# Reordering the end of the wide attention stage and the place of a weight unit in the stage behind it

## The chip, the cores and the metric

The kernel runs on the eight cores of one Trainium2 chip, two batches of the sixteen on each core, with no traffic between cores. The metric is the device time in microseconds of the slowest core, as the median of several runs. Lower is better.

## What is computed

Two post-norm decoder layers on x of 16 x 256 x 128, with a context of 16 x 1601 x 128. All is float32 at the interface:

```python
x = _layernorm(x + _L0_attn_ref(x, ...))          # rope attention, 16 heads of 8
x = _layernorm(x + _L0_xattn_ref(x, ctx, ...))    # wide attention: 16 heads of 64 against 1601 keys
x = _layernorm(x + _L0_ffn_ref(x, weight, disha)) # x @ weight.T + pooled @ disha
x = _layernorm(x + _L1_attn_ref(x, ...))          # chunked attention, 16 heads of 8, 256 keys
x = _layernorm(x + _L1_xattn_ref(x, ctx, ...))    # cross attention, 16 heads of 8, 1601 keys
x = _layernorm(x + _L1_ffn_ref(x, ...))           # router and 8 experts, 128 -> 512 -> 128
```

An attention is softmax(q k / sqrt(d)) v followed by an output product and a bias (the cross attention has neither). The change lies at the end of the second and third line (the wide attention's output product, its layer norm, the small product and its layer norm) and at the beginning of the fourth.

## The kernel before, in words

Each attention is one block, and all engines meet at the end of a block before the next begins. Inside a block each engine has its own instruction stream, written from one list of small **units**. Every engine walks the same list and issues its part of each unit, so the list sets the order on TensorE, ScalarE, VectorE and GpSimd alike. Nothing is reordered on the chip: an engine that waits in one unit holds all units behind it. On VectorE a list may pass through `delayed`, which pulls the row maxima forward past other units. A planner (`BankPlan`) gives units in turn one of three shared PSUM banks, and a unit's matmuls wait until the bank's use before has been released. Scores have two banks of their own, transposed scores another two (2 and 3, `psB`), the weighed sum one.

**The wide stage** (`wide_attention`) goes over two batches and eight head pairs a batch. For a pair it makes scores, takes row maxima on VectorE, recomputes the scores transposed (`scoresT`, L1476 and L1477), exponentiates them on ScalarE (L1597) and weighs the values (L1489). The row sums of the exponentials are added up by GpSimd (`sums`, L1646), in the last two pairs partly by VectorE (L1753). Behind the last pair stands `post`, written out by hand for the end of the second batch. Its units:

- `EA` 0 and 1: the output product of seven of the eight pairs, one half of the rows each (L1521)
- `FG`: the last pair's row sums over partitions by a matmul with ones (L1502), reciprocal (L1708), product with the weighed values into `ON` (L1710). `ON` lies in the second half of the buffer `QZ` ("queries_apart" in the trace)
- `EB`: the eighth pair added to both halves (L1526), bias (L1721), residual, layer norm statistics (L142, L145, L147). GpSimd takes the root (`root`, L1651), and `EN` normalizes into x (L1735)
- `FT`, `FW`, `FN`: transpose of x (L1533), the small product (L1540), its residual (L1729), statistics, root and normalization
- `first` 0 to 3 and `turn`: the first row maxima of the chunked attention (matmuls L809, maxima L832, the last small steps L840 and L843, the transpose L818, and its addition to the queries, L852)
- `v[0]` to `v[3]`: the chunked attention's values, two units that make them (64 small matmuls L627, a bias on VectorE L728) and two that transpose them (L633, L652)

GpSimd, once done with the sums, clears the values buffer for a later stage by `set_values` (L181, a drain, L183 for the ones). It takes the first root, waits for the seven-pair products, clears the second half of `QZ` (L1671) and takes the second root.

**The chunked stage** (`attention8` with `kind == "chunked"`) has eight rounds (two batches, four head groups). Beside its own work it makes the cross attention's keys and values from the context ("beside" units of `cross_context`). The first of these is the weight unit `W`, on VectorE alone. It waits for five loads that the block begins with (L455), scales a bias (L500), casts two weights to float16 (L502) and subtracts to get the low parts (L505). Every cross key unit's matmuls (L469) wait for it. In `attention8.units` this unit stands at the end of the first round (`cut_late`). The first round on VectorE: four row maxima, one more, `MT` 0 (the addition of the maxima to the queries, L852), then maxima, `Q` 0, `Q` 1, a maximum, `K` 0, `K` 1 (two VectorE steps each, L737 and L741, and one of GpSimd, L684 or L688), `W`. A `K` unit's VectorE part waits until GpSimd has taken the unit two before. The second round begins with the first cross key unit, a row maximum, `MT` 1, a row maximum and `V` 0 (L627, L728).

Of the kernel before, what the change touches and what calls it, by code (L numbers as in the profile page):

```python
# [15 lines left out]
ALU = mybir.AluOpType  # L16
# [6 lines left out]
QT = S // 128  # L23
# [85 lines left out]
def delayed(us):  # L109

    us = list(us)
    for i in range(len(us) - 1, 0, -1):
        if us[i][0] == "A" and us[i - 1][0] != "A":
            us[i - 1:i + 1] = us[i], us[i - 1]
    return us
# [60 lines left out]


def set_values(k, pool, b):

    VA = k.values[:].rearrange("k (b t h s) -> k b t h s", b=2, t=CKT, h=H)  # L180
    k.nc.gpsimd.memset(VA[:, b], 0.0)  # L181
    pool.drain()
    k.nc.gpsimd.memset(VA[:, b, :, :, DH:DH + 1], 1.0).then_inc(k.values_set, 1)  # L183

# [687 lines left out]
def attention8(k, kind, w, made, rows, beside=None, also=None, prologue_made=False, first_made=False, following=None):  # L872
# [29 lines left out]
    def units(b, g, ahead=False):  # L902
# [16 lines left out]
        cut_late = chunked and first and g == 0  # L919
        u = (delayed(u) if ahead else u) + besides[1] if cut_late else mixed(delayed(u) if ahead else u, besides[1 + b * NG + g])  # L920
        if also and last and g == 3:
# [361 lines left out]
def wide_attention(k, w, made, later, later_rows):  # L1283
# [25 lines left out]
    besides = {5: others[:1], 6: others[1:3], 7: others[3:5]}  # L1309
    NO_BANK = ("EN", "FN", "A", "first", "EB")  # L1310

# [21 lines left out]
    def bank_uses(b, us):  # L1333
# [3 lines left out]
    chunks, v = [("first", ch) for ch in range(later_rows.CA)], others[5:]  # L1337
    post = ([("EA", 0), ("EA", 1), v[0], v[1], ("FG", 0)] + chunks[:2] + [("EB",)] + chunks[2:] + [("EN",), ("turn", "chunked", ("MT", 3))]
            + [("FT",), v[2], ("FW",), v[3], ("FN",)])
    post_banks = (0, 1, 2, 2, 2, 2, 0, 1, 2, 0)  # L1340
    banks = (0, 1, 2)
# [38 lines left out]
    with ExitStack() as cx:  # L1380
# [28 lines left out]

        w_ld, started, o_ready = sem("weights_loaded"), sem("started"), sem("output_ready")  # L1410
        s_full, s_free = sem("scores_full"), sem("scores_maxed")
# [6 lines left out]
        with nc.Block() as block:  # L1418
# [25 lines left out]
            def _(pe):  # L1444
# [49 lines left out]
                def end(b, G, u):  # L1494
# [19 lines left out]
                    elif u[0] == "EA":  # L1514
                        pe.wait_ge(w_ld, 16 * len(loads))
                        begin(pe, b, u)
                        t = u[1]
                        for p in range(NP - 1):
                            if t == 0 and p == 0:
                                pe.wait_ge(o_ready, NB * NP - 1)  # L1520
                            last = nc.tensor.matmul(M(b, u)[:, 0:128], ON[:, p, t * 128:t * 128 + 128], wo[:, p, :],  # L1521
                                                    start=(p == 0), stop=False, skip_group_check=True)
                    elif u[0] == "EB":
                        pe.wait_ge(o_ready, NB * NP)
                        for t in range(QT):
                            nc.tensor.matmul(M(b, ("EA", t))[:, 0:128], ON[:, NP - 1, t * 128:t * 128 + 128], wo[:, NP - 1, :],  # L1526
                                             start=False, stop=True, skip_group_check=True).then_inc(filled(b, ("EA", t)), 1)
                    elif u[0] == "FT":
# [103 lines left out]
            def _(pool):  # L1632
# [33 lines left out]
                pool.wait_ge(pv_done, NB * NP * KT)  # L1666
                set_values(k, pool, 0)
                root(NB * 2 - 1)
                for t in range(QT):
                    take(pool, NB, ("EA", t))  # L1670
                nc.gpsimd.memset(k.QZ[:, 1], 0.0).then_inc(k.apart_set, 1)  # L1671
                root(NB * 2)

            @block.vector
            def _(dve):
# [28 lines left out]
                def end(b, be, G, gp, u):  # L1704
# [7 lines left out]
                    elif u[0] in ("EW", "EB"):  # L1712
# [5 lines left out]
                        else:  # L1718
                            for t in range(QT):
                                take(dve, b, ("EA", t))  # L1720
                                nc.vector.tensor_tensor(y[:, t], M(b, ("EA", t))[:, 0:128], bo[:, t],  # L1721
                                                        ALU.add).then_inc(freed(b, ("EA", t)), 1)
                        dve.drain()
# [601 lines left out]
```

## Time and profile before

| | us |
|---|---|
| median of 3 runs | 880.13 (879.96 to 880.64) |
| the profiled execution | 879.32 |
| span of its slowest core, core 0 | 877.5 |
| spans of the other seven cores | 872.6 to 876.6 |
| TensorE busy on core 0 | 738.4 (84%) |
| VectorE busy | 647.1 (74%) |
| ScalarE busy | 481.6 (55%) |
| GpSimd busy | 411.2 (47%) |

The span runs from the first to the last instruction of a core, and the device time holds 1.8 us more around it. Shares of the whole span are averages over six stages. The stages around the change are about 100 us of wide attention before 532.5 us, and the chunked attention from there to about 606 us. Times in the rows are us from the start of the span. A row of a timeline has its start, its length, engine, line, operation, output and inputs, and in brackets how long the engine sat idle before it and what released it.

### The profile page before, as it was taken

To read this page: it belongs to the slowest core of one execution; us is meant where nothing else is said; L and a number is where in the kernel's file an instruction comes from. 1 tells how busy PE (TensorE), PEld (TensorE's weight loads), DVE (VectorE), ACT (ScalarE), POOL (GpSimd) and SP (SyncE) were. 2 spreads that over 40 slices of the span, in tenths; PEclk is the share of its full clock that TensorE was granted. 3 is DMA by queue.
4 is the path that set the end of the run, shared out by engine and by line. 5 is a ranking of instruction groups with operands and counts; after the bars stand their busy time and mean duration, and the time that the engine had idled before them with its cause. 6 is when DMAs were issued, how large, how long until landed. Compare 5 with 4: busy or idle time off the path is not lost. (4 is left out here: it accounts for less than half of the span.)

```text
span 877.5 us, 16124 instructions; the slowest of 8 cores (872.6 to 877.5 us)
## 1 busy us (share of the span) xinstructions
PE 738.4 (84%) x5684; PEld 362.2 (41%) x5684; DVE 647.1 (74%) x1359; ACT 481.6 (55%) x910; POOL 411.2 (47%) x357
## 2 busy tenths in 40 slices
PE   1677885888889999999879957597799999999896
PEld 1333331444445555655545644343233333332443
DVE  2666867788888888788877865677887888883445
ACT  1244671345556666566544402393177777767785
POOL 4712440566666666576667761441212234310363
PEclk9989995899999999999999976699699999999998
DMA  6010103000000000000000001100010002100000
GB/s 180 12 41 6 30 1 111 1 20 20 20 20 19 20 20 20 21 19 20 20 20 19 15 2 38 26 1 10 4 34 29 28 5 70 51 1 1 1 1 12
DMA packets 20045, 21.69 MB, mean 25 GB/s; under 512 B 5076, under 2 KB 14038, under 8 KB 19966
## 3 DMA queue, kind: packets, MB, share of 16 engines
q1 hardware_dynamic: 18048, 18.81, 7.9%
q10 hardware_dynamic: 1918, 1.87, 0.8%
q8 instruction: 45, 0.74, 0.3%
q14 instruction: 34, 0.28, 0.1%
HBM read 12.27 MB, written 0.26 MB: 14 GB/s over the span
## 5 line engine op out<-in xcount | busy, mean ns | idle before, releaser
L1646 POOL TENSOR_TENSOR wide_acc<-wide_acc,exps 128x512 f32<-128x512 f32 (+1 forms) x164 | 209.6, 1278 | 88.6 <-ACT exps L1597 76.1
L1128 ACT ACTIVATE exps<-banks 128x512 f32<-128x512 f32 (+1 forms) x272 | 154.2, 599 | 99.1 <-PE banks L1027 97.2
L1597 ACT ACTIVATE exps<-banks 128x512 f32<-128x512 f32 (+1 forms) x208 | 122.3, 597 | 118.2 <-PE banks L1477 107.9
L1683 DVE TENSOR_REDUCE wide_mpart<-banks 128x1 f32<-128x400 f32 (+1 forms) x256 | 138.2, 572 | 47.7 <-PE banks L1455 36.1
L829 DVE TENSOR_REDUCE cross_mpart<-banks 128x1 f32<-128x400 f32 (+1 forms) x256 | 132.5, 569 | 26.5 <-PE banks L805 22.6
L1489 PE MATMUL banks<-exps,values 128*64 128x256 f32 (+1 forms) x832 | 111.9, 393 | 0.0
L1455 PE MATMUL banks<-keys,wide_Q 128*128 128x400 f16 (+1 forms) x256 | 84.8, 354 | 31.7 <-DVE wide_mpart L1683 23.4
L1476 PE MATMUL banks<-wide_Q,keys 128*128 128x256 f16 (+1 forms) x416 | 103.1, 276 | 0.7 <-DVEq L1702 0.7
L1477 PE MATMUL banks<-wide_Q,wide_whole 128*128 128x256 f16 (+1 forms) x416 | 102.8, 275 | 0.0
L805 PE MATMUL banks<-keys,queries_apart 128*128 128x400 f16 (+1 forms) x256 | 82.6, 357 | 9.7 <-DVE cross_mpart L829 7.6
L319 ACT ACTIVATE keys<-banks 64x512 f16<-64x512 f32 (+1 forms) x128 | 64.0, 500 | 46.5 <-PE banks L291 45.2
L1027 PE MATMUL banks<-queries_apart,keys 128*128 128x512 f16 (+1 forms) x208 | 79.3, 389 | 6.1 <-ACT exps L1128 2.3
L343 DVE TENSOR_TENSOR keys<-banks,keys 64x512 f16<-64x512 f32 (+1 forms) x128 | 73.5, 574 | 13.7 <-ACTq L320 9.8
L494 POOL TENSOR_TENSOR keys<-cross_raw,cross_hi 128x512 f16<-128x512 f32 (+1 forms) x32 | 30.2, 945 | 96.7 <-ACT cross_hi L487 96.5
L1040 PE MATMUL banks<-exps,values 128*32 128x256 f32 (+1 forms) x832 | 67.7, 398 | 0.0
L1489 PEld LDWEIGHTS banks<-exps,values 128*64 128x64 f32 (+1 forms) x832 | 51.4, 137 | 36.7 <-issue 18.7
L1455 PEld LDWEIGHTS banks<-keys,wide_Q 128*128 128x128 f16 x256 | 23.5, 98 | 85.6 <-DVE wide_mpart L1683 57.0
L300 PE MATMUL banks<-wide_wv_parts,contextT 128*128 128x512 f16 (+1 forms) x156 | 44.2, 395 | 10.2 <-DVEq L1219 3.3
L805 PEld LDWEIGHTS banks<-keys,queries_apart 128*128 128x128 f16 x256 | 22.8, 99 | 65.4 <-DVE cross_mpart L829 51.4
L1476 PEld LDWEIGHTS banks<-wide_Q,keys 128*128 128x128 f16 (+1 forms) x416 | 41.4, 100 | 19.0 <-ACT exps L1597 3.5
L1477 PEld LDWEIGHTS banks<-wide_Q,wide_whole 128*128 128x128 f16 (+1 forms) x416 | 41.5, 100 | 16.1 <-issue 0.5
L323 ACT ACTIVATE values<-banks 128x512 f32<-128x512 f32 (+1 forms) x52 | 30.9, 596 | 29.0 <-PE banks L300 28.7
(243 smaller groups left out, 1138.2 us busy)
## 6 DMA issues: line engine op xcount, KB each, us to landing
wide_whole<-keys SPq DMA_DIRECT2D x32, 200.1 KB, 3.1
moe_whole<-in_moe_w SPq DMA_DIRECT2D x16, 256.0 KB, 3.0
wide_whole<-in_ctx ACTq DMA_DIRECT2D x1, 768.0 KB
wide_whole<-in_ctx SPq DMA_DIRECT2D x1, 768.0 KB
wide_whole<-in_wide_wk ACTq DMA_DIRECT2D x1, 512.0 KB, 5.7
wide_whole<-in_wide_wv ACTq DMA_DIRECT2D x1, 512.0 KB, 8.1
queries_apart<-room SPq DMA_DIRECT2D x32, 16.0 KB, 1.8
room<-in_wide_wq SPq DMA_DIRECT2D x1, 512.0 KB, 3.4
```

Of the source, the lines that this page charges most:

```text
L343: nc.vector.tensor_tensor(K1[o, u[1] % 4, i, a:z], M(b, u)[r, 0:z - a], K1[r, u[1] % 4, i, a:z], ALU.subtract)
L805: last = nc.tensor.matmul(out[:, 0:z - a], QZ[:, par, 4 * g + j, t * 128:t * 128 + 128], KO[:, par, g, a:z], start=True, stop=True, skip_g ...
L829: nc.vector.tensor_reduce(mpart[:, t, j, part:part + 1], k.ps[:, score_banks[ch % AB], 0:cuts[part + 1] - cuts[part]], AX.X, ALU.max).then ...
L1027: nc.tensor.matmul(psB[0:kn[kt], i], KO[:, par, g, kt * 128:kt * 128 + kn[kt]], QZ[:, par, 4 * g + 2 * i:4 * g + 2 * i + 2, :], start=True ...
L1128: nc.scalar.activation(P[0:kn[kt], (g * STEPS + s) % 8].rearrange("p j q -> p (j q)"), psB[0:kn[kt], s % 2], ACT.Exp, scale=SCALE).then_in ...
L1455: nc.tensor.matmul(k.ps[:, SCORE_BANKS[ch % AB], 0:z - a], Q1[:, p % 4, i, t * 128:t * 128 + 128], K1[:, p % 4, i, a:z], start=True, stop= ...
L1476: nc.tensor.matmul(out, K1[:, p % 4, i, ks], Q1[:, p % 4, i, :], start=True, stop=False, skip_group_check=True)
L1477: last = nc.tensor.matmul(out, K2[:, p % 2, i, ks], Q2[:, p % 4, i, :], start=False, stop=True, skip_group_check=True)
L1489: last = nc.tensor.matmul(psO[i * DQ:(i + 1) * DQ, 0:S], V[0:kn[t], t, (2 * p + i) * DQ:(2 * p + i + 1) * DQ], P[0:kn[t], (p * KT + t) % 8 ...
L1597: nc.scalar.activation(P[0:kn[t], (p * KT + t) % 8].rearrange("k i q -> k (i q)"), psB[0:kn[t], (p * KT + t) % 2], ACT.Exp, scale=SCALE).t ...
L1646: nc.gpsimd.tensor_tensor(out[0:kn[t]], out[0:kn[t]], exps_of(p, t)[0:kn[t]], ALU.add).then_inc(p_summed, 1)
L1683: nc.vector.tensor_reduce(mpart[:, t, 1 - i, part:part + 1], k.ps[:, SCORE_BANKS[ch % AB], 0:cuts[part + 1] - cuts[part]], AX.X, ALU.max). ...
```

## The change

In `post` the last sums (`FG`) go between the two halves of the seven-pair product, one score chunk goes ahead of `EB`, and `EN` stands behind one more. The value units follow `EN`. `FW` goes ahead of `turn`, and the transposes of the values go behind it. The seven-pair product is written to the two transposed-score banks instead of two shared ones, with a semaphore of its own (`y_full`), and the shared banks are handed out anew. GpSimd clears eight of the thirteen key tiles of the values first and takes the first root. It clears the rest, the second half of `QZ` and sets the ones once x is normalized, and then takes the second root. In the chunked stage `W` goes right behind `MT` 0.

```diff
+def clear_values(k, b, first, end):
+    k.nc.gpsimd.memset(values_of(k)[:, b, first:end], 0.0)
+
+def set_ones(k, pool, b):
+    pool.drain()
+    k.nc.gpsimd.memset(values_of(k)[:, b, :, :, DH:DH + 1], 1.0).then_inc(k.values_set, 1)
...
-        u = (delayed(u) if ahead else u) + besides[1] if cut_late else mixed(delayed(u) if ahead else u, besides[1 + b * NG + g])
+        if cut_late:
+            u = delayed(u) if ahead else u
+            at = u.index(("MT", 0)) + 1
+            return u[:at] + besides[1] + u[at:]
+        u = mixed(delayed(u) if ahead else u, besides[1 + b * NG + g])
...
-    post = ([("EA", 0), ("EA", 1), v[0], v[1], ("FG", 0)] + chunks[:2] + [("EB",)] + chunks[2:] + [("EN",), ("turn", "chunked", ("MT", 3))]
-            + [("FT",), v[2], ("FW",), v[3], ("FN",)])
-    post_banks = (0, 1, 2, 2, 2, 2, 0, 1, 2, 0)
+    post = ([("EA", 0), ("FG", 0), ("EA", 1), chunks[0], ("EB",), chunks[1], ("EN",), v[0], chunks[2], v[1], ("FT",)] + chunks[3:]
+            + [("FW",), ("turn", "chunked", ("MT", 3)), v[2], v[3], ("FN",)])
+    post_banks = (2, 0, 1, 2, 0, 1, 2, 0)
...
                     elif u[0] == "EA":
                         pe.wait_ge(w_ld, 16 * len(loads))
-                        begin(pe, b, u)
+                        pe.wait_ge(e_done, NB * NP * KT)
...
-                            last = nc.tensor.matmul(M(b, u)[:, 0:128], ON[:, p, t * 128:t * 128 + 128], wo[:, p, :],
+                            last = nc.tensor.matmul(psB[:, t, 0:128], ON[:, p, t * 128:t * 128 + 128], wo[:, p, :],
...
-                            nc.tensor.matmul(M(b, ("EA", t))[:, 0:128], ON[:, NP - 1, t * 128:t * 128 + 128], wo[:, NP - 1, :],
-                                             start=False, stop=True, skip_group_check=True).then_inc(filled(b, ("EA", t)), 1)
+                            nc.tensor.matmul(psB[:, t, 0:128], ON[:, NP - 1, t * 128:t * 128 + 128], wo[:, NP - 1, :],
+                                             start=False, stop=True, skip_group_check=True).then_inc(y_full, 1)
...
                 pool.wait_ge(pv_done, NB * NP * KT)
-                set_values(k, pool, 0)
+                clear_values(k, 0, 0, 8)
                 root(NB * 2 - 1)
-                for t in range(QT):
-                    take(pool, NB, ("EA", t))
+                pool.wait_ge(x1_ready, NB)
+                pool.wait_ge(y_full, QT)
+                clear_values(k, 0, 8, KT)
                 nc.gpsimd.memset(k.QZ[:, 1], 0.0).then_inc(k.apart_set, 1)
+                set_ones(k, pool, 0)
                 root(NB * 2)
...
                             for t in range(QT):
-                                take(dve, b, ("EA", t))
-                                nc.vector.tensor_tensor(y[:, t], M(b, ("EA", t))[:, 0:128], bo[:, t],
-                                                        ALU.add).then_inc(freed(b, ("EA", t)), 1)
+                                dve.wait_ge(y_full, t + 1)
+                                nc.vector.tensor_tensor(y[:, t], psB[:, t, 0:128], bo[:, t], ALU.add)
```

## Rows read from the trace of the kernel before

**Rows 1.** Waits from 500 to 565 us: in total, times, longest (us).
```profile
PE banks L469 <- DVEq L506: 10.0, 1, 10.0
```

**Rows 2.** Timeline of the wide stage's end, all engines.
```profile
504.21 3.15 POOL L1646 TENSOR_TENSOR wide_acc<-wide_acc,exps 128x512 f32<-128x512 f32 x2 [0.24 <-ACT exps L1597]
...
505.98 3.39 PE L1521 MATMUL banks<-wide_wo,queries_apart 128*128 128x128 f32 x28
...
509.86 5.65 POOL L181 MEMSET values<- 128x6656 f32 x1 [0.15 <-issue]
510.47 1.02 DVE L728 TENSOR_TENSOR room<-banks,chunked_bv 128x512 f32<-128x512 f32 x1 [4.39 <-PE banks L627]
...
514.51 1.14 PE L1502 MATMUL banks<-keys,wide_ones 128*64 128x256 f32 x4
...
515.64 0.45 POOL L183 MEMSET values<- 128x208 f32 x1
515.76 1.76 DVE L1708 RECIPROCAL wide_rsum<-banks 128x256 f32<-128x256 f32 x1 [2.03 <-PE banks L1502]
...
518.13 1.23 PE L1526 MATMUL banks<-wide_wo,queries_apart 128*128 128x128 f32 x4 [1.51 <-DVEq L1711]
...
519.37 0.48 DVE L1721 TENSOR_TENSOR wide_y<-banks,wide_bo 128x128 f32<-128x128 f32 x2
...
522.24 3.51 POOL L1671 MEMSET queries_apart<- 128x4096 f16 x1
...
523.07 0.20 DVE L843 SCALAR_TENSOR_TENSOR minus_max<-chunked_mfull,minus_max 128x8 f16<-128x8 f32 x1
523.16 2.73 DVE L1735 TENSOR_SCALAR x<-wide_y,wide_mv,wide_rstd 128x128 f32<-128x128 f32 x2
...
529.46 0.42 DVE L1729 TENSOR_TENSOR wide_y<-banks,x 128x256 f32<-128x256 f32 x1 [2.26 <-PE banks L1540]
...
531.88 0.61 DVE L1735 TENSOR_SCALAR x<-wide_y,wide_mv,wide_rstd 128x128 f32<-128x128 f32 x2 [0.81 <-POOL wide_rstd L1651]
```

**Rows 3.** Windows: width, busy PE, PEld, DVE, ACT, POOL, clock, DMA, GB/s.
```profile
514.00:516.00 2.00, 2.00 (x11) 0.98 (x12) 0.24 (x1) 0.00 (x0) 1.88 (x2) 0.59 0.00 0
...
536.00:538.00 2.00, 0.65 (x6) 0.35 (x5) 1.19 (x4) 0.43 (x1) 0.00 (x0) 0.50 0.65 219
538.00:540.00 2.00, 2.00 (x23) 1.24 (x25) 1.45 (x5) 0.98 (x2) 0.00 (x0) 0.50 0.00 1
```

**Rows 4.** Line L1710: ns min/median/max, first and last start.
```profile
L1710 DVE TENSOR_TENSOR queries_apart<-wide_oT,wide_rsum x16: 424/764/1273, 192.8 to 517.6; 128x256 f32<-128x256 f32 x16
```

**Rows 5.** Timelines of the chunked stage's beginning, VectorE.
```profile
539.12 1.18 DVE L852 TENSOR_TENSOR queries_apart<-banks,queries_apart 32x256 f16<-32x256 f16 x4
...
542.92 0.69 DVE L832 TENSOR_REDUCE chunked_mfull<-banks 128x2 f32<-128x512 f32 x1 [1.82 <-PE banks L809]
...
551.01 0.74 DVE L741 SCALAR_TENSOR_TENSOR room<-banks,chunked_lo,chunked_bk_low 128x512 f16<-128x512 f32 x1
...
552.97 2.38 DVE L502 CAST cross_wv_parts<-cross_wv 128x128 f16<-128x128 f32 x1
...
556.04 0.28 DVE L505 TENSOR_TENSOR cross_wv_parts<-cross_wv,cross_wv_parts 128x128 f16<-128x128 f32 x1
558.48 0.69 DVE L832 TENSOR_REDUCE chunked_mfull<-banks 128x2 f32<-128x512 f32 x1 [2.15 <-PE banks L809]
...
563.59 0.69 DVE L832 TENSOR_REDUCE chunked_mfull<-banks 128x2 f32<-128x512 f32 x1 [1.20 <-PE banks L809]
```

**Rows 6.** The same stretch on GpSimd and on TensorE.
```profile
545.12 2.40 POOL L688 TENSOR_TENSOR room<-room 128x512 f16<-128x512 f32 x1 [13.28 <-DVEq L744]
...
552.94 2.33 POOL L684 TENSOR_TENSOR room<-room 128x512 f16<-128x512 f32 x1 [0.18 <-issue]
...
556.50 1.44 PE L469 MATMUL banks<-contextT,cross_wk_parts 128*128 128x512 f16 x3 [10.03 <-DVEq L506]
...
560.49 1.87 PE L627 MATMUL banks<-room 128*32 128x64 f32 x64
```

More of the change, by code:

```diff
@@ L175, in core_buffers, with values_of @@
     return k
+def values_of(k):
+    return k.values[:].rearrange("k (b t h s) -> k b t h s", b=2, t=CKT, h=H)
+def clear_values(k, b, first, end):
[3 more added lines that the diff above has]
+    k.nc.gpsimd.memset(values_of(k)[:, b, :, :, DH:DH + 1], 1.0).then_inc(k.values_set, 1)
 def set_values(k, pool, b):
[L180 to L183, printed above, removed]
+    clear_values(k, b, 0, CKT)
+    set_ones(k, pool, b)
 class Room:
@@ L1309, in wide_attention @@
     besides = {5: others[:1], 6: others[1:3], 7: others[3:5]}
-    NO_BANK = ("EN", "FN", "A", "first", "EB")
+    NO_BANK = ("EN", "FN", "A", "first", "EA", "EB")
     def units(p, b):
@@ L1408, in wide_attention @@
         rstd = sb("rstd", [128, QT])
-        w_ld, started, o_ready = sem("weights_loaded"), sem("started"), sem("output_ready")
+        w_ld, started, o_ready, y_full = sem("weights_loaded"), sem("started"), sem("output_ready"), sem("output_product_full")
         s_full, s_free = sem("scores_full"), sem("scores_maxed")
```

## The prediction

> **What bounds the kernel here.** The shares of the whole span say little: TensorE is busy most of it, but both edits lie where it stands still. I read three views. First the waits from 500 to 565 us: TensorE's longest stop is 10.0 us, once, in front of the first cross key product (L469), and what ends it is VectorE's drain behind the weight unit W [rows 1]. Then the timeline of the wide stage's end: from the last exponentials to the block's last instruction at 531.88 + 0.61 = 532.49, no engine is full. It is a chain: seven-pair product, value unit 0, its bias, value unit 1, its bias (a second 1.02 us), and only then the last sums, ending at 514.51 + 1.14 = 515.65, then reciprocal, EB, layer norm, FT, FW, layer norm. Both value units and the last sums share one bank, so each waits for the one before. Inside it one normalization takes 2.73 us where the later one takes 0.61, exactly beside GpSimd's clearing of QZ (522.24 to 525.75) [rows 2]. Last the timelines of the chunked stage's first two rounds, for part 2. All engines meet between the two blocks, so what each part gives back adds up.
>
> **Part 1, the wide stage's end.** Times are on the clock of the trace before.
>
> The 14 of 28 instructions of EA 0 take half of 3.39 us: 505.98 to about 507.6. FG needs GpSimd's last sum, done at 504.21 + 3.15 = 507.36, so it starts at 507.6 at once. The last four of its eight instructions took 1.14 us, in a stretch with a mean granted clock of 0.59: it fell there from the upper level (2.4 GHz) to the lower (1.2 GHz), after TensorE had stood waiting for the value units' biases [rows 2, 3]. With TensorE busy without break from 505.98 I take 1.1, an estimate from EA's spacing of 0.12 us for half the columns, clock at the upper level. FG ends at 508.7, 6.9 us earlier, and the reciprocal starts at 508.8. From its start to EB's start was 518.13 - 515.76 = 2.37 us, so EB starts at 511.2. TensorE meanwhile does EA 1 and score chunk 0, whose operand is ready (GpSimd is past it at 509.86). VectorE must take chunk 0's maxima (0.69) first, so the bias step starts at 511.9. From that step to the end of the root was 522.24 - 519.37 = 2.87 us, so the root is done at 514.8. With a further 0.69 for chunk 1 beside the root and 0.61 for the normalization, x is ready at about 515.7. It was 523.16 + 2.73 = 525.9, so this point comes 10.2 us earlier [rows 2].
>
> Unknown here: L1710 and the residual addition, with two SBUF inputs each, now run beside the clearing of the values' first part (8 of 13 tiles of 5.65 us: 3.48 us, 509.86 to 513.3). The trace has L1710 from 0.424 to 1.273 us, none of them beside a clearing [rows 4]. Below: 0.43. Above: it waits out the clearing, from 510.6 to 513.3, which is 2.7 us more. I take 0.43, since on the row where a clearing held VectorE back the stalled instruction was a TENSOR_SCALAR, while L728 beside the same clearing kept 1.02 us [rows 2].
> The Trainium skill (SBUF — State Buffer, Practical consequences) says that a VectorE instruction with two SBUF inputs contends with a GpSimd instruction that reads SBUF, not with one that only writes it; by that rule the value 0.43 holds and the sum stays, without it the sum loses 2.7 us.
>
> From 515.7 two queues run side by side. **GpSimd**: rest of the values 5/13 of 5.65 = 2.17, QZ 3.51, ones 0.45 and about 0.2 of gaps, so free at 522.0; a root takes 0.8, done at 522.8. **VectorE**: V0 1.02, chunk 2 0.69, V1 1.02, chunk 3 0.69, the steps up to the maxima 0.5 (from a maximum's end to L843's at 523.27), FW's addition and statistics 1.6 (529.46 to 531.88 less the 0.81 idle), add of the maxima 1.2 as at L852, normalization 0.6, and some 0.6 of gaps: 7.9 us, so 523.6. The root is wanted at 521.5 and comes at 522.8, behind the addition of the maxima, which ends at about the same time [rows 2, 5]. FW's variance step is a TENSOR_SCALAR like L1735 and can stand behind the clearing until 522.0: 0 to 0.5 us more. TensorE is under this: FW's product is done by 519.2 even at the lower clock. The transposes of the values end 1 us before VectorE. The block ends at about 523.8 instead of 532.49. The gain is 8.7; with 0.1 for ends not met, **8.6**. Bounds: 5.9 (both two-input steps held) and 9.2. The new banks for EA cost nothing: the last exponentials that they wait for are also what the last weighing waits for. SP issues nothing in this part.
>
> **Part 2, W behind MT 0.** VectorE gets to W at 539.12 + 1.18 = 540.3. Its five loads are in by then: DMA moved 219 GB/s from 536 to 538 us and 1 GB/s in the next two [rows 3]. Before, W took from the end of K1's part at 551.75 to 556.32, 4.6 us, of which most is waiting for GpSimd: the second cast (2.38) ends with GpSimd's L684 (552.94 to 555.27). From there to the end is 1.05 us; with the parts ahead I estimate 1.5 alone. At 540.3 GpSimd is idle, so W ends at 541.9. VectorE then takes one maximum (0.69) and meets the one at 542.92, before which it sat idle for 1.82. So W costs nothing in its new place; at its old length it would cost 2 us. What is queued behind it (a maximum, Q0) keeps its time [rows 5, 6].
>
> TensorE no longer waits for W from 556.50 - 10.03 = 546.5 on. The next things late: the bank of the first cross key unit (Q1's), MT 1's bank (K0's), and last value unit V0's bank, K1's, which VectorE frees at 551.01 + 0.74 = 551.75, held itself by GpSimd, which takes one such unit after the other from 545.12 on (four of 2.3 to 2.4 us). V0's matmuls started at 560.49; now at 551.85, 8.6 us earlier. VectorE then has two maxima and MT 1 to catch up (2.6 us, to 554.4), where the third maximum stood at 563.59: 9.2 earlier, if TensorE is at its upper clock; at the lower one V0 alone is 1.87 us and that maximum comes at 555.8, 7.8 earlier [rows 5, 6]. GpSimd's chain (to 555.27) then stands in front of the cross keys, 4 us before it did, and it sits idle later on. I take **8.5**, bounds 6.4 (as for the first maximum, 558.48 to 552.1) and 9.2.
>
> **Sum.** 8.6 + 8.5 = 17.1. The profiled execution took 879.32 (span 877.5 and 1.8 around it), 0.8 below the median of 880.13. It becomes 862.2, the median 863.0.
>
> **Rivals.**
> - *Only the clearing hurts.* If L1710 and what follows stand behind the clearing, part 1 gives 5.9: 865.7. For: 2.73 us at L1735. Against: L728 beside the same clearing. Chance 0.12.
> - *GpSimd in place of W.* It is busy from 545.12 to 555.27 almost without a break [rows 6]. If TensorE's restart hangs on it and not on W, part 2 gives 556.5 - 555.4 = 1.1: 870.4. For: both ended within 1.2 us of each other. Against: the key units' matmuls wait for W and a bank alone, and the scores of that round for operands of the round before. Chance 0.07.
> - *More.* TensorE still has the lower clock from 536 to 540 us. If the denser end keeps it up into the next block, half of its dense stretch there (2.0 us of 538 to 540, more behind it) comes back, some 1.5 us [rows 3]: 861.5 down to 860.3 with the upper bounds. Chance 0.1.
> - *Slower.* VectorE stands in W for its loads, with the maxima and Q0 behind it, and TensorE and GpSimd behind those. Each us that the loads land after 541 costs one. It decides only beyond 17 us, 20 us after they did before: above 882. Against: they landed by 538. Chance 0.02.
> - *The change does not do it*: a chain I haven't seen holds the block's end and the second round. About 880. Chance 0.02.
>
> **Numbers.** What I forecast has 0.67. The likeliest time is 863.0. The range takes in the bounds of both parts: 880.13 - 9.2 - 9.2 - 1.0 for part of the clock is 860.7; 880.13 - 5.9 - 6.4 is 867.8. About 0.2% (1.8 us) is what can be told from no change. Every case but the last two is faster by more than that.
>
> **What would show it.** L1502's last eight at 507.6; EB's L1526 at 511.2; L1735 at 515 with two of 0.3 us; L1710 at 0.43 (or ending with the clearing); the block's end at 523.8; the roots' second start right behind L183. In the chunked block, on its own clock, W at 7.5 us lasting 1.5, no stop of TensorE over 3 us in front of L469, V0 about 8.6 us earlier. Wrong if TensorE stops as long at another line, if the clearing stretches VectorE's steps, or if the second round starts early and the block's end doesn't.

## The result and the profile after

The changed kernel takes 866.59 us (median of 4 runs) against 880.38 us for the kernel before on the same chip (4 runs): 0.9835 of it, 95% interval 0.9818 to 0.9852. That is 13.8 us faster, inside the range of 860.7 to 867.8, and 3.3 us less than the 17.1 of the sum. In some executions one die shows a lower granted clock and the whole takes longer: the ratios, here and below, leave them out, the medians do not. The profiled execution took 866.56 us. Its page begins:

```profile
span 864.8 us, 16125 instructions; the slowest of 8 cores (860.0 to 864.8 us)
## 1 busy us (share of the span) xinstructions
PE 738.3 (85%) x5684; PEld 360.5 (42%) x5684; DVE 641.0 (74%) x1359; ACT 481.7 (56%) x910; POOL 412.4 (48%) x358
```

TensorE has the same work, and VectorE's busy time is 6 us shorter. Some 5 of these were no work: the normalization beside the clearing of QZ takes 0.60 us instead of 2.73, and W's instructions, which stood behind GpSimd's, fill 1.6 us instead of 4.4.

The timeline of the wide stage's end, core 7, answers to [rows 2]. Lines have moved: L1535 is the seven-pair product (L1521 before), L1516 the last sums, L1724 the reciprocal, L1726 the product into `ON` (L1710), L1540 `EB`, L1750 the normalization (L1735), L183 the zeros, L188 the ones, L1686 QZ, L1744 the residual of `FW`.

```profile
505.00 1.83 PE L1535 MATMUL banks<-wide_wo,queries_apart 128*128 128x128 f32 x14
506.75 0.66 PE L1516 MATMUL banks<-wide_acc,wide_ones 128*64 128x256 f32 x4
507.97 1.76 DVE L1724 RECIPROCAL wide_rsum<-banks 128x256 f32<-128x256 f32 x1 [2.91 <-PE banks L1516]
508.82 3.52 POOL L183 MEMSET values<- 128x4096 f32 x1 [0.15 <-issue]
509.81 0.43 DVE L1726 TENSOR_TENSOR queries_apart<-wide_oT,wide_rsum 128x256 f32<-128x256 f32 x1
510.34 0.71 PE L1540 MATMUL banks<-wide_wo,queries_apart 128*128 128x128 f32 x4 [0.52 <-DVEq L1727]
...
513.92 0.60 DVE L1750 TENSOR_SCALAR x<-wide_y,wide_mv,wide_rstd 128x128 f32<-128x128 f32 x2 [0.22 <-POOL wide_rstd L1665]
514.61 2.23 POOL L183 MEMSET values<- 128x2560 f32 x1 [0.73 <-DVEq L1752]
516.78 3.51 POOL L1686 MEMSET queries_apart<- 128x4096 f16 x1
519.08 0.42 DVE L1744 TENSOR_TENSOR wide_y<-banks,x 128x256 f32<-128x256 f32 x1
520.43 0.45 POOL L188 MEMSET values<- 128x208 f32 x1
520.50 0.40 DVE L147 TENSOR_SCALAR wide_ve<-wide_mv 128x2 f32<-128x2 f32 x1
...
521.96 0.60 DVE L1750 TENSOR_SCALAR x<-wide_y,wide_mv,wide_rstd 128x128 f32<-128x128 f32 x2
```

From the start of the seven-pair product to the block's end it is 522.56 - 505.00 = 17.56 us, where it was 532.49 - 505.98 = 26.51. The 2.73 us normalization is 0.60, since GpSimd now clears behind it. L1726 keeps 0.43 us beside the clearing of the values (508.82 to 512.34).

The waits from 500 to 565 us hold no stop of 10 us any more. The longest of TensorE that are left are 2.4 us between the two blocks (L1041) and 2.3 in front of a transpose at the wide stage's end (L828). Inside the chunked stage the longest is 2.0. It stands in front of a value unit's 64 small matmuls (L637, L627 before), as its bank is free only after K1's VectorE part (L751):

```profile
PE banks L828 <- DVE minus_max L853: 3.7, 2, 2.3
PE banks L637 <- DVE room L751: 2.7, 2, 2.0
PE banks L1041 <- PEq L1432: 2.4, 1, 2.4
```

The chunked stage's beginning on the same core (TensorE and VectorE), to be read from the block's end at 522.56:

```profile
529.96 3.64 PE L637 MATMUL banks<-room 128*32 128x64 f32 x128 [0.20 <-ACT room L653]
530.49 0.23 DVE L510 TENSOR_SCALAR cross_lob<-cross_bk,cross_lo 128x4 f32<-128x4 f32 x1
...
531.87 0.28 DVE L515 TENSOR_TENSOR cross_wv_parts<-cross_wv,cross_wv_parts 128x128 f16<-128x128 f32 x1
...
534.52 0.39 PE L819 MATMUL banks<-room,queries_apart 128*128 128x256 f16 x2
...
535.56 0.68 DVE L747 TENSOR_TENSOR room<-banks,chunked_bq 128x512 f32<-128x512 f32 x1
...
538.51 0.82 PE L479 MATMUL banks<-contextT,cross_wk_parts 128*128 128x512 f16 x3
...
543.77 1.76 PE L637 MATMUL banks<-room 128*32 128x64 f32 x64 [2.00 <-DVE room L751]
...
547.71 0.69 DVE L842 TENSOR_REDUCE chunked_mfull<-banks 128x2 f32<-128x512 f32 x1 [1.41 <-PE banks L819]
548.43 1.03 DVE L738 TENSOR_TENSOR room<-banks,chunked_bv 128x512 f32<-128x512 f32 x1
```

W is 1.66 us long (530.49 to 532.15) against the 4.6 that it filled before. But Q0's VectorE part (L747) starts 13.0 us after the block's end. Before, with the block's end at 532.49, it started 11.2 after, and the 128 small matmuls of Q0 and Q1 ahead of it took 2.95 us, not 3.64:

```profile
539.61 2.95 PE L627 MATMUL banks<-room 128*32 128x64 f32 x128
...
543.65 0.69 DVE L737 TENSOR_TENSOR room<-banks,chunked_bq 128x512 f32<-128x512 f32 x1
```

V0's matmuls start 21.2 after the block's end, where they started 28.0 after (560.49 in [rows 6]): 6.8 earlier, not 8.6. TensorE's granted clock in windows of the changed kernel's core 7 (the number behind GpSimd's busy time) shows a fall at about 520, a rise just before 534, 11 us after the block's end, and another fall at 544, under V0:

```profile
520.00:522.00 2.00, 0.57 (x4) 0.18 (x2) 1.66 (x9) 1.19 (x2) 1.43 (x3) 0.53 0.00 0
532.00:534.00 2.00, 2.00 (x65) 1.51 (x61) 0.85 (x2) 0.00 (x0) 0.00 (x0) 0.56 0.00 0
534.00:536.00 2.00, 2.00 (x77) 1.27 (x76) 1.05 (x2) 0.60 (x1) 0.00 (x0) 1.00 0.04 8
...
544.00:546.00 2.00, 2.00 (x66) 1.55 (x55) 1.96 (x5) 0.00 (x0) 1.82 (x2) 0.50 0.35 66
```

Cores of one execution differ among each other by up to 4.6 us in stretches that nobody changed, so I cut every profiled execution at the same GpSimd instructions and took the mean of its eight cores. "Wide" goes from the start of the first zeros to the start of the second wide root, "chunked" from there to the first chunked root, "rest" from the second chunked root to the end. Beside them stand the starts of Q0's and V0's VectorE parts (L747 and L738, L737 and L728 in kernels built on the one before) in us from the wide block's end, as the span of the cores. Where the text says when the clock rose, it is on the same scale, from the granted clock of each core:

| kernel | wide | chunked | rest | Q0 | V0 |
|---|---|---|---|---|---|
| before | 21.40 | 65.01 | 268.65 | 10.6 to 11.2 | 31.2 to 31.8 |
| changed | 12.15 | 59.32 | 269.84 | 11.9 to 13.1 | 25.0 to 25.9 |
| wide end alone | 12.16 | 65.02 | 267.70 | 10.5 to 12.0 | 30.9 to 31.6 |
| weight unit alone | 21.15 | 58.60 | 269.04 | 11.6 to 12.6 | 24.7 to 25.3 |
| weight unit on VectorE only | 12.16 | 57.81 | 267.80 | 10.9 to 11.9 | 23.7 to 24.1 |
| shares shifted alone | 21.12 | 65.85 | 268.09 | 11.6 to 12.6 | 31.7 to 32.9 |
| sums behind product | 13.71 | 58.53 | 269.90 | 12.1 to 12.4 | 24.7 to 25.3 |
| zeros in one part | 13.66 | 58.69 | 269.60 | 12.2 to 12.5 | 24.7 to 25.3 |
| values ahead, own banks | 15.98 | 58.11 | 270.20 | 11.2 to 12.7 | 22.7 to 25.6 |
| values ahead, one bank | 19.00 | 57.75 | 269.87 | 11.2 to 12.8 | 22.8 to 25.6 |
| TensorE kept busy | 12.18 | 56.79 | 269.14 | 10.3 | 22.8 to 23.5 |
| maximum behind queries | 12.15 | 57.69 | 268.51 | 10.3 | 23.0 to 24.6 |
| weight unit longer | 12.15 | 59.26 | 269.01 | 12.9 to 13.1 | 24.4 to 26.0 |
| maximum behind queries, TensorE kept busy | 12.17 | 57.13 | 268.62 | 9.6 | 23.1 to 23.8 |

Wide gave 9.25 and chunked 5.69. The rest is the same code in all of them and still moves between 267.7 and 270.2; the changed kernel's profile happened to have 1.2 more of it than the one before. The verdicts below therefore go by the stretch first and by the time second.

### The profile page after: what moved, and what is told of

It reads as the page before. It is cut to its first block and busy times, and to the rows that moved or that the text cites. A ratio compares the mean times of both kernels' runs of the same rounds, so it can differ in the third digit from the quotient of the medians.

```text
span 864.8 us, 16125 instructions; the slowest of 8 cores (860.0 to 864.8 us)
## 1 busy us (share of the span) xinstructions
PE 738.3 (85%) x5684; PEld 360.5 (42%) x5684; DVE 641.0 (74%) x1359; ACT 481.7 (56%) x910; POOL 412.4 (48%) x358
## 5 line engine op out<-in xcount | busy, mean ns | idle before, releaser
L1469 PE MATMUL banks<-keys,wide_Q 128*128 128x400 f16 (+1 forms) x256 | 84.8, 354 | 31.6 <-DVE wide_mpart L1699 23.3
L1041 PE MATMUL banks<-queries_apart,keys 128*128 128x512 f16 (+1 forms) x208 | 79.9, 393 | 6.0 <-ACT exps L1142 2.3
L1469 PEld LDWEIGHTS banks<-keys,wide_Q 128*128 128x128 f16 x256 | 23.5, 98 | 85.6 <-DVE wide_mpart L1699 56.9
L333 ACT ACTIVATE values<-banks 128x512 f32<-128x512 f32 (+1 forms) x52 | 30.9, 596 | 29.0 <-PE banks L310 28.7
```

What stands on the lines that cost most here:

```text
L1041: nc.tensor.matmul(psB[0:kn[kt], i], KO[:, par, g, kt * 128:kt * 128 + kn[kt]], QZ[:, par, 4 * g + 2 * i:4 * g + 2 * i + 2, :], start=True ...
L1469: nc.tensor.matmul(k.ps[:, SCORE_BANKS[ch % AB], 0:z - a], Q1[:, p % 4, i, t * 128:t * 128 + 128], K1[:, p % 4, i, a:z], start=True, stop= ...
```

## The experiments

**Each part alone.** The first run is the changed kernel with the old place of W:

```diff
-        if cut_late:
-            u = delayed(u) if ahead else u
-            at = u.index(("MT", 0)) + 1
-            return u[:at] + besides[1] + u[at:]
-        u = mixed(delayed(u) if ahead else u, besides[1 + b * NG + g])
+        u = (delayed(u) if ahead else u) + besides[1] if cut_late else mixed(delayed(u) if ahead else u, besides[1 + b * NG + g])
```

> The changed kernel with the weight unit W back at the end of the chunked stage's first round; the wide stage's end as changed. If the two parts add up, this gives the wide part alone. In the two traces the stretch from GpSimd's first zeros to the last wide root shrank by 9.25 us in the mean of the eight cores (21.40 to 12.15), and the block's end on the profiled cores by 8.9: I expect 871.3, 9.0 under the kernel before. Rival, the early end is partly lost at the meeting of the engines because the next block then waits longer at W: under 7 us of gain, above 873.4.

869.69 us against 879.33, ratio 0.9883 (0.9870 to 0.9896). Wide 12.16, chunked 65.02 as before: nothing of the early end is lost at W. This run also shows the clock by itself, as TensorE's order in the chunked stage is that of the kernel before. On five cores the clock rose only 11.0 to 11.1 us after the block's end (8.5 to 9.2 before), the 128 small matmuls took 3.64 us, and Q0's VectorE part started at 12.0, 0.9 later than before. Where it rose at 7.9, Q0 started at 10.5.

The second is the kernel before with the new place of W.

> The kernel before with only W moved behind MT 0. In the two traces the stretch from the last wide root to the first chunked root shrank by 5.7 us (65.01 to 59.32 in the mean of eight cores), where I had forecast 8.5. If the parts add up: 874.6. Rival, the shortfall of 2.7 belongs to the combination (a different state of TensorE's clock at the block's start) and W alone gives the forecast 8.5: 871.9.

873.36 against 879.33, ratio 0.9934 (0.9916 to 0.9951): 5.8 us. Chunked 58.60, 6.4 under before. The shortfall against 8.5 belongs to moving W itself, and only 0.7 of it to the combination. The two ratios multiply to 0.9818, the changed kernel has 0.9835: the parts add up within what is measured.

**Where the 2.8 us of the weight unit went.** TensorE's list holds W too, though it issues nothing for it. A round's list is cut into four equal shares, laid between the transposed scores:

```python
def share(us, s):
    n = len(us)
    return us[n * s // STEPS:n * (s + 1) // STEPS]
```

With W at the end of fifteen units the third share is (A 2,1), Q0, Q1, (A 2,2); with W behind MT 0 it is X, (A 2,1), Q0, Q1, and (A 2,2) goes behind a transposed score and a weighing. VectorE takes Q0 only after (A 2,2). The next run leaves W out of its new place on all engines but VectorE:

```diff
-            at = u.index(("MT", 0)) + 1
+            at = u.index(("MT", 0)) + 1 if ahead else len(u)
```

> The changed kernel, with W behind MT 0 in VectorE's list only; in the lists of TensorE, ScalarE and GpSimd, where W issues nothing, it stays at the end. Theory of the shares: a round's list is cut into four equal shares laid between the steps, so the empty W pushes X into the third share and the third row maximum's scores (after Q0 and Q1) into the fourth, behind a transposed score and a weighing; VectorE takes Q0 only after that maximum, which starts 1.9 us later after the block's start than before (13.0 against 11.2). Then Q0 comes back to about 11.2 us after the block's start and the time falls by 1 to 1.9 us: 864.7 to 865.6. Rival, the later rise of TensorE's clock is a cause by itself and the order costs nothing: 866.6, Q0 still at 13.

864.09 against 879.33, ratio 0.9826 (0.9810 to 0.9843). Chunked 57.81, 1.5 under the changed kernel, Q0 at 10.9 on six of eight cores. Core 1, whose wide block ends at 523.70:

```profile
530.83 2.72 PE L637 MATMUL banks<-room 128*32 128x64 f32 x128
533.48 0.39 PE L819 MATMUL banks<-room,queries_apart 128*128 128x256 f16 x2
...
534.61 0.68 DVE L747 TENSOR_TENSOR room<-banks,chunked_bq 128x512 f32<-128x512 f32 x1
```

The maximum's scores stand right behind Q0's and Q1's matmuls, and these took 2.72 us, not 3.64. So the clock differed too: it rose 7.8 to 8.7 us after the block's end on these six cores, and 10.8 to 11.4 us after it on seven of the changed kernel's eight. The other two, cores 2 and 4, are the comparison at the same clock: it rose at 11.0 to 11.2, the matmuls took 3.64 us, and Q0 still started at 11.9, one us earlier than in the changed kernel. Core 2, block's end 523.44:

```profile
530.57 3.64 PE L637 MATMUL banks<-room 128*32 128x64 f32 x128
...
535.38 0.68 DVE L747 TENSOR_TENSOR room<-banks,chunked_bq 128x512 f32<-128x512 f32 x1
```

Their stretches are 57.84 and 57.81, against 59.29 to 59.52 on those seven cores. One us of that comes straight from the order. The rest goes with V0, whose 64 matmuls came on these two cores before the clock fell again (1.10 us instead of 1.70 to 1.94). The theory of the shares holds. The two intervals of the times overlap, so the time alone would not tell it.

The same shift of shares on the kernel before, W's VectorE part left at the end:

```diff
-        u = (delayed(u) if ahead else u) + besides[1] if cut_late else mixed(delayed(u) if ahead else u, besides[1 + b * NG + g])
+        if cut_late:
+            u = delayed(u) if ahead else u
+            at = u.index(("MT", 0)) + 1 if not ahead else len(u)
+            return u[:at] + besides[1] + u[at:]
+        u = mixed(delayed(u) if ahead else u, besides[1 + b * NG + g])
```

> The kernel before, with the empty W of TensorE's, ScalarE's and GpSimd's lists moved behind MT 0 and VectorE's W left at the end: only the shares shift, nothing else. Theory of the shares: Q0, Q1, K0, K1 and with them W, which ends the 10 us stop, come 1.0 to 1.9 us later, so 881.4 to 882.3. Rival, shares cost nothing: 880.4.

879.86 against 879.33, ratio 1.0004 (0.9994 to 1.0015): by the time undecided. Chunked 65.85, 0.84 more than before, Q0 at 12.2 to 12.6 on seven of eight cores. Core 1, block's end 533.23, the matmuls at 2.89 us as before and the maximum's scores a transposed score and a weighing behind them:

```profile
540.62 2.89 PE L627 MATMUL banks<-room 128*32 128x64 f32 x128 [0.20 <-ACT room L643]
...
544.33 0.39 PE L809 MATMUL banks<-room,queries_apart 128*128 128x256 f16 x2
...
545.49 0.69 DVE L737 TENSOR_TENSOR room<-banks,chunked_bq 128x512 f32<-128x512 f32 x1
```

So the order alone moves Q0 by 1.1 to 1.2 us. The stretch lost less than the 1.0 to 1.9 that I expected. Of the 1.8 that Q0 is late in the changed kernel the rest, 0.6 to 0.7, goes with the 128 matmuls: 3.64 us instead of 2.89, since the clock rose later under them. The wide end alone, with the old order and 3.64 us, had Q0 0.9 late, so the two pieces add up to the whole within 0.2.

**The clock as a cause of its own.** 116 matmuls that nobody reads were added to the changed kernel, 36 behind each of two steps of the wide end, six ahead of each of the four score units (A 1, 0 to 3) of the first round, and 20 ahead of its transposed maxima:

```diff
+                def keep_busy(n):
+                    pe.wait_ge(ot_ready, NB * NP)
+                    for _ in range(n):
+                        nc.tensor.matmul(psO[:, 0:128], ident16[:], ident16[:], start=True, stop=True, skip_group_check=True)
...
                 for u in post:
                     unit(NB, 0, u)
+                    if u[0] in ("FW", "FN"):
+                        keep_busy(36)
...
                     elif u[0] == "A":
+                        if chunked and b == 0 and g == 0 and u[1] == 1:
+                            for _ in range(6):
+                                nc.tensor.matmul(psO[:, 0:128], ident16[:], ident16[:], start=True, stop=True, skip_group_check=True)
...
                     elif u[0] == "MT":
+                        if chunked and b == 0 and g == 0:
+                            for _ in range(20):
+                                nc.tensor.matmul(psO[:, 0:128], ident16[:], ident16[:], start=True, stop=True, skip_group_check=True)
```

> The changed kernel with matmuls added whose product nobody reads: 36 of 128 columns behind FW, 36 at the end of the wide stage's TensorE list, and in the chunked stage's first round 6 ahead of each of the first maxima's scores and 20 ahead of the first transposed maxima, all where TensorE stood idle. Theory of the clock: the level at which TensorE goes into the next block, and when it rises there, is a cause of its own. With the upper level kept, the 128 small matmuls of Q0 and Q1 take 2.2 instead of 3.6 us and X and the scores ahead of them some 0.5 less, so VectorE takes Q0 at about 11 us after the block's start instead of 12.9 and the stretch from the last wide root to the first chunked root falls from 59.3 to 57.5 us: 864.8. Rival, GpSimd and VectorE set these times and the clock costs nothing: 866.6 or above.

863.70 against 879.40, ratio 0.9810 (0.9794 to 0.9826). Chunked 56.79, the lowest of all: 2.5 under the changed kernel, with the shares still shifted and more work on TensorE. I had expected 57.5, and Q0 at 11 where it came at 10.3. Core 0, whose wide block ends at 522.55; 36 of the added matmuls took 2.17 us, and the 128 of Q0 and Q1 took 1.99:

```profile
520.22 2.17 PE L1567 MATMUL banks<-identity 128*128 128x128 f16 x36
...
529.03 1.99 PE L637 MATMUL banks<-room 128*32 128x64 f32 x128 [0.62 <-ACT room L653]
...
532.89 0.68 DVE L747 TENSOR_TENSOR room<-banks,chunked_bq 128x512 f32<-128x512 f32 x1
```

The window of the block's end on that core has the clock at the upper level, where the changed kernel had 0.53:

```profile
520.00:522.00 2.00, 2.00 (x36) 1.99 (x35) 1.66 (x9) 1.07 (x2) 1.41 (x3) 1.00 0.03 8
```

**More out of the order.** In the next run, built on the one with W's place on VectorE only, VectorE also takes the third maximum behind Q0 and Q1:

```diff
+            if ahead:
+                u.remove(("A", 2, 2))
+                at = u.index(("Q", 1)) + 1
+                u = u[:at] + [("A", 2, 2)] + u[at:]
```

> As the run with W in VectorE's list only, and in that list the third row maximum (A 2, 2) behind Q0 and Q1, in the order in which TensorE makes them. VectorE then takes Q0 as soon as its 64 matmuls are done, some 1.5 to 1.8 us before that maximum's scores: Q0 at 9.4 us after the block's start instead of 10.9 and everything behind GpSimd's four query and key units as much earlier, up to the value unit. Stretch 56.2 us (57.8 with W on VectorE alone, 59.3 in the changed kernel), 1.5 us under that run: ratio to before 0.981. Rival, what sets the stretch is not this chain but the maxima, and the stretch stays at 57.8.

863.63 against 879.40, ratio 0.9819 (0.9803 to 0.9836). A miss: Q0 came to 10.3, not 9.4, because VectorE, behind W, still had the maximum before it to do, and the stretch is 57.69, as without the edit. Most cores fall in two groups. On cores 1, 2 and 7 the clock stayed up under V0 (V0's bias at 23.0, chunked 57.05 to 57.07), on 0, 3, 4 and 5 it fell (24.5 to 24.6, 58.18 to 58.27). Core 6, where it fell later and came back sooner, lies between (57.51). What the order saves at Q0 is lost again before V0: its matmuls start 19.6 us after the block's end on all eight cores, and on six cores of the run that it is built on they started at 19.1. The trace shows where. Behind the moved maximum VectorE's small step L850 (0.20 us in the runs without the move) starts 0.2 us after GpSimd's second query unit instead of ahead of it, and takes 1.7 us, on all eight cores. K1, whose bank V0 waits for, then comes 7.9 us after Q0 instead of 6.8. Core 0:

```profile
538.39 2.40 POOL L698 TENSOR_TENSOR room<-room 128x512 f16<-128x512 f32 x1 [0.28 <-issue]
...
538.64 1.70 DVE L850 SCALAR_TENSOR_TENSOR minus_max<-chunked_mfull,zero 128x8 f16<-128x8 f32 x1
```

Both together, that order and the 116 matmuls:

> Both: the order of the run with the third maximum behind the queries, and the unread matmuls that keep TensorE busy. If order and clock are two causes they add up in part (Q0 can start no earlier than X's copy and 64 matmuls allow, about 8.5 us after the block's start): stretch 55.3, ratio to before 0.980. Rival, the clock's part is in the order's: no less than the order alone.

863.41 against 879.40, ratio 0.9823 (0.9806 to 0.9840), chunked 57.13, a miss by 1.8 us: it is more than with the kept clock alone, though Q0 starts 0.7 earlier. Order and clock don't add up. V0's matmuls start 18.9 us after the block's end, and 18.6 with the kept clock alone, as L850 takes 1.7 us here too. The clock was down under V0 on all cores of both runs (V0's 64 matmuls took 1.80 to 1.94 us): the unread matmuls did not keep it up there.

**Does W itself cost anything in its new place?** Its subtractions were made three times over.

> The changed kernel with W's two subtractions made three times over, 2.2 us more VectorE work in its new place. VectorE sat idle 1.99 us before the row maximum behind it, so by the theory that W costs nothing there the time moves by 0 to 0.3: 866.6. Rival, W's length shows in full, and then W itself costs its 1.7 us: 868.8.

869.06 against 879.40, ratio 0.9834 (0.9815 to 0.9852), chunked 59.26 against 59.32. Core 2: W from 531.51 to 535.11, 3.6 us, and Q0 13.0 us after the block's end at 523.60, as in the changed kernel.

```profile
531.51 0.23 DVE L510 TENSOR_SCALAR cross_lob<-cross_bk,cross_lo 128x4 f32<-128x4 f32 x1
...
534.83 0.28 DVE L521 TENSOR_TENSOR cross_wv_parts<-cross_wv,cross_wv_parts 128x128 f16<-128x128 f32 x1
535.23 1.49 DVE L848 TENSOR_REDUCE chunked_mfull<-banks 128x2 f32<-128x512 f32 x2
```

So W costs nothing in the changed kernel, but only because TensorE is later still. With the longer W VectorE goes from W to Q0 almost without a pause. The 2 us that were free are used up, and on core 3, where the clock rose early (8.8 us after the block's end), Q0 started at 12.8, where the changed kernel's core 5 with the same rise had 11.9. In the run with W on VectorE only the normal W already stands on the path. Core 0, block's end 524.38:

```profile
532.32 0.23 DVE L510 TENSOR_SCALAR cross_lob<-cross_bk,cross_lo 128x4 f32<-128x4 f32 x1
...
533.69 0.28 DVE L515 TENSOR_TENSOR cross_wv_parts<-cross_wv,cross_wv_parts 128x128 f16<-128x128 f32 x1
534.09 1.29 DVE L842 TENSOR_REDUCE chunked_mfull<-banks 128x2 f32<-128x512 f32 x2
535.30 0.68 DVE L747 TENSOR_TENSOR room<-banks,chunked_bq 128x512 f32<-128x512 f32 x1
```

Q0 starts at 10.9 there, and at 10.5 in the wide end alone with the same rise of the clock and W elsewhere.

**The wide end piece by piece.** First the place of the last sums:

```diff
-    post = ([("EA", 0), ("FG", 0), ("EA", 1), chunks[0], ...
+    post = ([("EA", 0), ("EA", 1), ("FG", 0), chunks[0], ...
```

> The changed kernel with FG behind both halves of the seven-pair product. FG's matmuls then start 14 instructions later, 1.7 us (505.00 to 506.75 in the trace after), and as reciprocal, EB, root and normalization are one chain and both queues behind x start from its end, the whole 1.7 shows: stretch from GpSimd's zeros to the last wide root 13.9 instead of 12.15, time 868.3 by the scale of 866.6. Rival, the sums of GpSimd were what FG waited for, or the chain has slack elsewhere: under 0.5 us.

Wide 13.71, 1.56 more, as expected. The time did not follow: 866.74 against 879.35, ratio 0.9846 (0.9819 to 0.9872), since chunked came out 0.79 shorter. Net 0.8 us.

> The changed kernel with the values' zeros and ones in one go ahead of the first root, and only the clearing of QZ behind x. GpSimd is then free 5.65 + 0.1 + 0.45 us after 508.82, at 515.0, where the first root was started at 513.18: x 1.9 us later. Behind x GpSimd has only 3.5 us and the second root waits for VectorE, whose 7.9 us follow as before: the block's end 1.9 us later less up to 0.3, stretch 13.8, time about 868.3. Rival, the second root was held by GpSimd's zeros behind x, so what the first root loses the second gains back: 866.6.

```diff
-                clear_values(k, 0, 0, 8)
+                clear_values(k, 0, 0, KT)
+                set_ones(k, pool, 0)
                 root(NB * 2 - 1)
...
-                clear_values(k, 0, 8, KT)
                 nc.gpsimd.memset(k.QZ[:, 1], 0.0).then_inc(k.apart_set, 1)
-                set_ones(k, pool, 0)
```

Wide 13.66, 1.5 more; chunked 0.63 less; 867.07 against 879.35, ratio 0.9859 (0.9825 to 0.9893). Net 0.9 by the stretches. Core 7 shows a clearing holding VectorE's variance step, not only GpSimd's root: the clearing ends at 509.52 + 5.65 = 515.17, and the step, otherwise 0.17 us, ends at 515.20.

```profile
509.52 5.65 POOL L183 MEMSET values<- 128x6656 f32 x1 [0.15 <-issue]
...
513.64 1.56 DVE L147 TENSOR_SCALAR wide_ve<-wide_mv 128x2 f32<-128x2 f32 x1
...
515.62 0.69 POOL L1665 TENSOR_TENSOR wide_rstd<-wide_ve,minus_half 128x2 f32<-128x2 f32 x1
```

Then the value units, ahead of the sums again. With a bank each:

```diff
+    post = ([("EA", 0), ("EA", 1), v[0], v[1], ("FG", 0), chunks[0], ("EB",), chunks[1], ("EN",), chunks[2], ("FT",)] + chunks[3:]
...
+    post_banks = (0, 1, 2, 2, 0, 1, 2, 0)
```

> The changed kernel with both value units ahead of FG again (and FG behind both product halves), but with a bank each. TensorE: FG starts at about 510.5 instead of 506.75; VectorE does both biases first and starts the reciprocal 3.7 us later. Behind x VectorE has 2.0 us less to do, but GpSimd has its 6.2 us of zeros and the root as before, so the second root and the block's end stay 3.4 to 3.7 us later: 870.1. Rival, VectorE alone sets the block's end: 1.7 later, 868.3.

Wide 15.98, 3.83 more; 869.39 against 879.35, ratio 0.9880 (0.9853 to 0.9907). As expected, and against the rival: GpSimd's zeros behind x set this end.

The same with `post_banks = (2, 2, 2, 2, 0, 1, 2, 0)`, one bank for both and the sums:

> As the run with the value units ahead, and both of them and FG in one bank, as in the kernel before. Each then waits for the bias of the one before it: FG starts at about 512.8, 2.2 us later than with a bank each, and if TensorE's clock falls meanwhile up to 0.6 more. Block's end 5.7 to 6.3 us later than in the changed kernel: 872.3 to 872.9. Rival, the banks cost nothing: as the run with own banks.

Wide 19.00, 6.85 more than in the changed kernel, 0.5 above what I expected; 872.05 against 879.35, ratio 0.9902 (0.9873 to 0.9932). The shared bank is worth 3.0 us of the wide stretch by itself.

## Why the prediction was right, and where it missed

**Part 1** held: 8.6 forecast, 9.25 by the stretch, 8.95 to the block's end; the wide end alone took 9.6 us off the time (879.33 to 869.69). On the clock that starts with the seven-pair product I had the reciprocal at 2.8 us (measured 2.97), x ready at 9.7 (9.5), the block's end at 17.8 (17.6). The choice between 0.43 us and 2.7 more for L1710 beside a clearing fell right: 0.43. The Trainium skill's rule (SBUF — State Buffer, Who interferes with whom, Practical consequences), that two SBUF inputs contend with GpSimd's reads and not with its writes, agrees with it. The same section says that a tensor_scalar can run in a mode that takes both SBUF ports of VectorE, and that of it and a GpSimd instruction the one that starts second is blocked until the first is done. The row of the zeros in one part agrees: a TENSOR_SCALAR waits out a clearing to within 0.03 us. The pieces, by the runs: the sums between the halves 1.6, zeros in two parts 1.5, the value units behind x 2.3 more (15.98 against 13.71), a bank each 3.0. That is 8.4 of the 9.25. The first two were each undone alone in the changed kernel, so they need not add up exactly, and the rest was not tried one by one.

**Part 2** was right about what W's stop was and missed in size: 8.5 forecast, 5.7 measured (6.4 alone), which is below its own lower bound of 6.4. W's stop is gone, W is 1.66 us long where I had estimated 1.5, it costs nothing in the changed kernel (weight unit longer), and V0's bank did become the next wait, at 2.0 us. The step that failed is the sentence that what is queued behind W "(a maximum, Q0) keeps its time". I had followed VectorE's queue alone. W also stands, empty, in TensorE's list, and its place there shifts the shares: Q0 1.2 us later (shares shifted alone). The second miss is the clock: I took V0's start from K1 and let the 128 small matmuls keep their 2.95 us, but the clock rose later under them (3.64 us). Together Q0 came 1.8 late, and GpSimd's four query and key units and V0's bank with it: from Q0's VectorE part to V0's matmuls it is 8.2 us, as in the forecast, and V0 started 6.8 us earlier, not 8.6. For the third maximum I had 9.2 us with the upper level under V0, 7.8 with the lower, and took 8.5 between them. It was the lower on all eight cores (V0's 64 matmuls took 1.70 to 1.94 us). With 1.8 for Q0 that leaves 6.0, and the maximum at 547.71 is 6.0 earlier than the one at 563.59, each from its block's end. The stretch of 5.7 holds what follows too.

That the time fell inside the range is in part luck. The range adds up the bounds of both parts. Part 2 fell below its own, part 1 at 9.25 was at the top of its (5.9 to 9.2), and in the sum the two errors met.

The rival "GpSimd in place of W" (1.1 us) is out. The rival "more", a clock kept up by the denser end, did not come by itself. The clock stayed up until 1.5 to 2.8 us before the block's end and fell there. It came back later than before on seven of eight cores, 10.8 to 11.4 us after the block's end where it had been 8.5 to 9.2. The kernel with TensorE kept busy shows what a kept clock is worth: 2.5 us of the stretch against the 1.5 that I had given it.

The remaining 1.2 us between the sum of the stretches and the whole lie in stages with the same code, whose length changes by 2.5 us from kernel to kernel. What sets their phase was not tried.

**What stays open.** TensorE kept busy is the fastest by ratio (0.9810), but its interval overlaps that of the changed kernel; only the stretch (56.79 against 59.32) tells them apart. Why the later start of the block (sums behind product, zeros in one part) gives back 0.6 to 0.8 in the chunked stretch I only argue: on their cores the clock was back 9.3 to 10.0 us after the block's end, on seven cores of the changed kernel 10.8 to 11.4. The changed kernel's core 5, where it was back at 8.7, has Q0 at 11.9 and a stretch of 58.80, against 59.29 to 59.52 on the others, which speaks for it. No run sets the moment of the rise by itself.

## What to carry to other kernels

- Where one list is written for all engines, an entry that is empty on an engine is still a place in it. Follow a moved unit through every engine's list, the ones that issue nothing for it above all, and see which boundaries of shares it crosses.
- Between two ends of a chain ask which shared buffer puts independent work in a line: here one bank for three units was 3.0 us and cost one line to undo. Give the waits that are nobody's work (zeros, values for a later stage) to the place behind the result that the chain needs, and check that their engine isn't needed for the chain's next step.
- One more maximum (0.6 us) ahead of it put a 0.2 us step of VectorE just behind the start of a GpSimd instruction, where it took 1.7. After moving a VectorE unit read the lengths of the small steps behind it.
- Gains of 1 to 2 us that make TensorE's idle pieces start elsewhere can be paid back at once by its clock. Judge them by the stretch on all cores, compare cores where the clock rose at the same moment, and try the clock by itself with matmuls nobody reads.

## What the hardware showed that I had not expected

- The same 128 small matmuls took 1.99, 2.72, 2.89, 2.95 and 3.64 us in five kernels, by when the clock rose under them, and 2.31 to 3.64 us on the eight cores of one execution (W on VectorE only). In the run with the value units ahead and a bank each the cores of one execution split into two groups, chunked 56.66 to 56.74 and 58.94 to 58.97 us. On the first the clock rose 7.7 to 7.9 us after the block's end and stayed up under V0, on the second it rose at 10.9 and fell again under V0.
- 116 matmuls without a reader, where TensorE had stood idle, took 2.5 us out of the stretch behind them.
